# The last sequence's MLP and gated layer in two halves of 256 rows, around gated layer 6's down projection

## The edit

For sequence 3, everything behind the attention is split into two halves of two chunks. On TensorE, the MLP's two halves now stand ahead of gated layer 6's turns and down projection, and gated layer 7's gate and up follow it half by half. On VectorE, the attention sum and its statistics come before the second scale computation of layer 6, both halves' MLP inputs and residuals come before its rounding, and the two halves' MLP sums and inputs for layer 7 come after it and before layer 6's residual sum. GpSimd and ScalarE follow the same order. The MLP and layer 7 use all eight banks; the hidden products of the MLP take three in turn, gate and up of layer 7 four, and the last down projection two, one for each half. The last residual sum and its store are made in two halves too.

```diff
 def spread(x, axis, n):
@@ -269,19 +275,22 @@
             return bank(2 + 2 * q if i == 0 else 6 + q)
 
         def gu_bank(f, c, j):
-            return bank(2 * c + j if f == NFFN - 1 else 6 + j)
+            return bank(2 + 2 * (c % 2) + j if f == LAST_F else 6 + j)
 
         def hT_bank(f, c):
-            return bank(c % 2 if f == NFFN - 1 else 6)
-
-        def down_bank(f):
-            return bank(2 if f == NFFN - 1 else 7)
-
-        def m1_bank(s, j):
-            return bank(j if s == B - 1 else 7 - j % 2)
-
-        def m2_bank(s):
-            return bank(4 if s == B - 1 else 7)
+            return bank(6 + c % 2 if f == LAST_F else 6)
+
+        def down_of(f, c):
+            return bank(c // HC)[:, (c % HC) * P:(c % HC + 1) * P] if f == LAST_F else bank(7)[:, c * P:(c + 1) * P]
+
+        def m1_bank(j):
+            return bank(7 - j % 2)
+
+        def m1_half_bank(h, j):
+            return bank(2 + (h * NJ + j) % 3)[:, 0:HS]
+
+        def half_of(x, s, h):
+            return x[:, s * NT + h * HC:s * NT + (h + 1) * HC]
...
-            for s in range(B):
+            for s in range(LAST):
                 sp.wait_ge(e["x_ready"], B + s + 1)
                 sp.dma_start(x_of(out, s), of(X, s)).then_inc(s_out, 16)
-            sp.wait_ge(s_out, 16 * B)
+            for h in range(HALVES):
+                sp.wait_ge(e["x_ready"], LAST_F + h + 1)
+                sp.dma_start(x_of(out, LAST)[:, h * HC:(h + 1) * HC], half_of(X, LAST, h)).then_inc(s_out, 16)
+            sp.wait_ge(s_out, 16 * (LAST + HALVES))
...
+            def last_attended(h):
+                v.wait_ge(e["wo_done"], NS)
+                v.tensor_tensor(last_xb(h), last_xb(h), in_chunks(bank(5)[:, h * HS:(h + 1) * HS]), ALU.add).then_inc(e["att_ready"], 1)
+                v.wait_ge(e["att_ready"], LAST + h + 1)
+                statistics("mlp", LAST + h, last_xb(h))
+
+            def last_mlp_input(h):
+                v.wait_ge(e["gyT_psum"], LAST)
+                normalise("mlp", LAST + h, last_xb(h), Yg[:, h * HC:(h + 1) * HC], w["g2"], w["be2"]).then_inc(e["gy_ready"], 1)
+
+            def last_residuals(h):
+                v.wait_ge(e["gy_ready"], LAST + h + 1)
+                step(v.tensor_tensor(last_xb(h), last_xb(h), spread(w["mb2"], 1, HC), ALU.add))
+                step(v.tensor_tensor(half_of(X, LAST, h), last_xb(h), half_of(X, LAST, h), ALU.add))
+
+            def last_add_mlp(h):
+                v.wait_ge(e["m2_psum"], LAST + h + 1)
+                v.tensor_tensor(half_of(X, LAST, h), half_of(X, LAST, h), in_chunks(bank(h)[:, 0:HS]), ALU.add).then_inc(e["x3_ready"], 1)
+                v.wait_ge(e["x3_ready"], LAST + h + 1)
+                statistics("ffn", LAST_F + h, half_of(X, LAST, h))
+
+            def last_ffn_input(h):
+                v.wait_ge(e["fyT_psum"], LAST_F)
+                v.wait_ge(e["hq_ready"], NG * LAST_F)
+                y = Yf[:, h * HC:(h + 1) * HC]
+                a, m, b_ = (x[:, at + h * HS:at + (h + 1) * HS] for x, at in ((flat_fm, 0), (flat_fm, S), (flat_fb, 0)))
+                flat = y.rearrange("p c k -> p (c k)")
+                step(normalise("ffn", LAST_F + h, half_of(X, LAST, h), y))
+                scaled_down(step, v, flat, a, P)
+                rounded(step, v, a, m, b_)
+                scaled_up(step, v, a, m, b_, flat, P).then_inc(e["fy_ready"], 1)
+
+            def last_down(h):
+                v.wait_ge(e["hqT_used"], LAST_F * NT + (h + 1) * HC)
+                v.tensor_tensor(half_of(X, LAST, h), half_of(X, LAST, h), in_chunks(bank(h)[:, 0:HS]), ALU.add).then_inc(e["x_ready"], 1)
...
             scales(6, 0)
+            for h in range(HALVES):
+                last_attended(h)
             scales(6, 1)
-            attended(B - 1)
+            for h in range(HALVES):
+                last_mlp_input(h)
+            for h in range(HALVES):
+                last_residuals(h)
             to_grid(6, 0)
-            mlp_input(B - 1)
             to_grid(6, 1)
-            both_residuals(B - 1)
+            for h in range(HALVES):
+                last_add_mlp(h)
+            for h in range(HALVES):
+                last_ffn_input(h)
             down_sum(6)
-            add_mlp(B - 1)
-            ffn_norm(7)
-            ffn_scaled_down(7)
-            ffn_rounded(7)
             scales(7, 0)
             scales(7, 1)
             to_grid(7, 0)
             to_grid(7, 1)
-            down_sum(7)
+            for h in range(HALVES):
+                last_down(h)
...
             scaled(6, 0)
+            for h in range(HALVES):
+                norm_of("mlp", LAST + h, HC)
             scaled(6, 1)
-            norm_of("mlp", B - 1)
             rescaled(6, 0)
             rescaled(6, 1)
-            norm_of("ffn", 7)
+            for h in range(HALVES):
+                norm_of("ffn", LAST_F + h, HC)
             product(7, 0)
             product(7, 1)
...
+            def last_mlp_yT(h):
+                a.wait_ge(e["gyT_psum"], LAST + h + 1)
+                a.copy(YTg[:, h * HS:(h + 1) * HS], bank(h)[:, 0:HS]).then_inc(e["gyT_ready"], 1)
+
+            def last_mlp_hidden(h, j):
+                a.wait_ge(e["m1_psum"], (LAST + h) * NJ + j + 1)
+                a.wait_ge(e["m2_psum"], LAST)
+                a.activation(G[:, j, h * HS:(h + 1) * HS], m1_half_bank(h, j), ACT.Gelu, bias=w["mb1"][:, j:j + 1]).then_inc(e["g_ready"], 1)
+
+            def last_ffn_yT(h):
+                a.wait_ge(e["fyT_psum"], LAST_F + h + 1)
+                a.wait_ge(e["gu_psum"], LAST_F * NT)
+                a.copy(YTf[:, h * HS:(h + 1) * HS], bank(5 + h)[:, 0:HS]).then_inc(e["fyT_ready"], 1)
...
+            for h in range(HALVES):
+                last_mlp_yT(h)
+                for j in range(NJ):
+                    last_mlp_hidden(h, j)
             for c in range(NT):
                 hidden_T(6, c)
-            mlp_yT(B - 1)
-            for j in range(NJ):
-                mlp_hidden(B - 1, j)
-            ffn_yT(7)
-            for c in range(NT):
-                gate_up_out(7, c)
+            for h in range(HALVES):
+                last_ffn_yT(h)
+                for c in range(h * HC, (h + 1) * HC):
+                    gate_up_out(7, c)
             for c in range(NT):
                 hidden_T(7, c)
...
             def gate_up_of(f, c):
-                t.wait_ge(e["fyT_ready"], f + 1)
-                if c and f < NFFN - 1:
-                    t.wait_ge(e["gu_ready"], f * NT + c)
-                elif f and c == 0:
-                    t.wait_ge(e["x_ready"], f)
+                if f < LAST_F:
+                    t.wait_ge(e["fyT_ready"], f + 1)
+                    if c:
+                        t.wait_ge(e["gu_ready"], f * NT + c)
+                    elif f:
+                        t.wait_ge(e["x_ready"], f)
+                else:
+                    t.wait_ge(e["fyT_ready"], f + c // HC + 1)
+                    t.wait_ge(e["g_ready"], (LAST + HALVES) * NJ)
+                    if c >= 2:
+                        t.wait_ge(e["gu_ready"], f * NT + c - 1)
                 for j in range(2):
                     ins = t.matmul(gu_bank(f, c, j)[:, 0:NF], YTf[:, c * P:(c + 1) * P], w_gu[:, j * NF:(j + 1) * NF], start=True, stop=True)
                 ins.then_inc(e["gu_psum"], 1)
...
+                if f == LAST_F:
+                    t.wait_ge(e["fyT_ready"], f + HALVES)
+                    t.wait_ge(e["x_ready"], f)
+                    if c >= 2:
+                        t.wait_ge(e["hqT_ready"], n - 1)
...
             def down(f, c):
                 t.wait_ge(e["hqT_ready"], f * NT + c + 1)
+                if f == LAST_F:
+                    t.wait_ge(e["x3_ready"], LAST + c // HC + 1)
                 for k in range(3):
                     wd = min(P, NF - k * P)
-                    ins = t.matmul(down_bank(f)[:, c * P:(c + 1) * P], hqT[0:wd, c % 2, k * P:(k + 1) * P], w_dn[0:wd, k, :],
+                    ins = t.matmul(down_of(f, c), hqT[0:wd, c % 2, k * P:(k + 1) * P], w_dn[0:wd, k, :],
                                    start=(k == 0), stop=(k == 2))
                 ins.then_inc(e["hqT_used"], 1)
...
+            def last_mlp_yT(h):
+                t.wait_ge(e["gy_ready"], LAST + h + 1)
+                for c in range(HC):
+                    ins = t.transpose(bank(h)[:, c * P:(c + 1) * P], Yg[:, h * HC + c, :], ident)
+                ins.then_inc(e["gyT_psum"], 1)
+
+            def last_mlp_hidden(h, j):
+                i = h * NJ + j
+                t.wait_ge(e["gyT_ready"], LAST + h + 1)
+                if i >= 3:
+                    t.wait_ge(e["g_ready"], LAST * NJ + i - 2)
+                t.matmul(m1_half_bank(h, j), w["w1"][:, j * P:(j + 1) * P], YTg[:, h * HS:(h + 1) * HS], start=True, stop=True)\
+                    .then_inc(e["m1_psum"], 1)
+
+            def last_mlp_out(h):
+                t.wait_ge(e["g_ready"], (LAST + h + 1) * NJ)
+                for c in range(HC):
```

(88 more changed lines are left out.)

## The program it belongs to

```python
x = x + memory(layernorm(x))
x = x + ffn(layernorm(x))
x = x + attention_and_mlp(layernorm(x))
x = x + ffn(layernorm(x))

def attention_and_mlp(x):            # cut
    h = ln(x) * g1 + beta1
    x = x + linear_attention(h) @ wo            # 16 heads of 64
    h2 = ln(x) * g2 + beta2
    return x + (gelu(h2 @ w1 + b1) @ w2 + b2)   # 128 -> 512 -> 128

def ffn(x):                          # fp4_linear quantises x and w in blocks of 16
    h = silu(fp4_linear(x, w_gate)) * fp4_linear(x, w_up)      # 128 -> 352
    return fp4_linear(h, w_down)                               # 352 -> 128
```

## Where the time went without the edit

| | before |
|---|---|
| time, median of 3 runs | 781.3 us (777.54 to 784.89) |
| time of the profiled execution | 784.58 us |
| its span | 782.8 us |
| TensorE busy | 649.0 us (83%) |
| VectorE busy | 510.8 us (65%) |
| ScalarE busy | 294.8 us (38%) |
| GpSimd busy | 227.6 us (29%) |

### Profiler output for the unedited kernel

One profiled execution on the slowest core, in us unless ns is written; L12 is line 12 of the kernel. 1 busy time (PEld: TensorE's weight loads), 2 busy tenths in 40 slices (PEclk: granted clock), 3 DMA queues, 4 the chain that ended last, 5 costly groups with the idle time before them and its releaser, 6 DMA issues.

```text
span 782.8 us, 12049 instructions
## 1 busy us (share of the span) xinstructions
PE 649.0 (83%) x4231; PEld 532.6 (68%) x4231; DVE 510.8 (65%) x1353; ACT 294.8 (38%) x608; POOL 227.6 (29%) x286
## 2 busy tenths in 40 slices
PE   3998798998779767989988998999979969993744
PEld 3677687767758645777776876877868757872523
DVE  4369865466956873886668657875795575738135
ACT  1513324303342223334544374346544644350221
POOL 1167610454571224221222032212230321015022
PEclk9859889757997687999999998999999999996766
DMA  6300000000000000000000000000000000000000
GB/s 165 142 1 2 1 2 0 1 0 1 1 1 1 1 0 1 1 2 1 1 1 1 3 1 1 1 1 1 1 1 15 1 1 1 4 13 0 15 0 13
DMA packets 7393, 7.81 MB, mean 10 GB/s; under 512 B 1190, under 2 KB 6822, under 8 KB 7206
## 3 DMA queue, kind: packets, MB, share of 16 engines
q1 hardware_dynamic: 7334, 7.04, 2.9%
HBM read 5.47 MB, written 1.57 MB: 9 GB/s over the span
## 4 chain that ended last, share of the span: by engine, by line
PE 55%; DVE 29%; issue 8%; ACT 4%; POOL 2%; DMA 0%; POOLq 0%; DVEq 0%; SPq 0%; ACTq 0%
PE PS L1442 5%; PE PS L1519 4%; PE PS L1396 4%; PE PS L1547 3%; PE PS L1489 3%; PE PS L1490 3%; PE PS L1528 3%; DVE LBD L451 3%; DVE fb L341 2%; PE PS L1463 2%; PE PS L1496 2%; PE PS L1558 2%; PE PS L1545 2%; DVE LAT L619 2%; PE PS L1573 2%
## 5 line engine op out<-in xcount | busy, mean ns | idle before, releaser
L619 DVE SCALAR_TENSOR_TENSOR LAT<-PS,LXc 128x512 f32<-128x512 f32 x64 | 41.2, 686 | 74.7 <-ACT LXc L1135 74.7
L1547 PE MATMUL PS<-kT,R 128*128 128x65 f32 x512 | 72.5, 265 | 0.8 <-POOL LBD L953 0.7
L1547 PEld LDWEIGHTS PS<-kT,R 128*128 128x128 f32 x512 | 68.7, 194 | 5.5 <-issue 4.1
L951 POOL TENSOR_TENSOR LBD<-LBD 128x130 f32<-128x130 f32 x32 | 13.3, 415 | 180.8 <-DVE LBD L647 180.8
L640 DVE TENSOR_TENSOR R<-PS,w_a 128x512 f32<-128x512 f32 x64 | 41.1, 683 | 36.1 <-PE PS L1519 36.1
L1067 ACT COPY LTb<-PS 128x256 f32<-128x256 f32 x80 | 28.5, 374 | 86.3 <-PE PS L1381 86.0
L1128 ACT ACTIVATE LXc<-PS 128x512 f32<-128x512 f32 x64 | 38.2, 597 | 60.4 <-PE PS L1489 52.1
L1396 PE MATMUL PS<-LXc,LTb 128*128 128x128 f32 (+1 forms) x384 | 59.9, 304 | 0.0
L1396 PEld LDWEIGHTS PS<-LXc,LTb 128*128 128x128 f32 x384 | 56.7, 223 | 2.5 <-issue 1.2
L1519 PE MATMUL PS<-LAT 64*128 64x128 f32 x512 | 39.7, 297 | 17.3 <-DVE LTb L659 17.3
L875 POOL TENSOR_TENSOR nrstd<-nvar,mhalf 128x4 f32<-128x4 f32 x24 | 24.6, 1025 | 93.0 <-DVE nvar L384 92.9
(11 more groups left out here) (252 smaller groups left out, 1589.3 us busy)
## 6 DMA issues: line engine op xcount, KB each, us to landing
w_b<-pack_b SPq DMA_DIRECT2D x1, 3011.0 KB, 12.9
X<-x SPq DMA_DIRECT2D x4, 256.0 KB, 3.5
y<-X SPq DMA_DIRECT2D x4, 256.0 KB, 2.3
w_a<-pack_a SPq DMA_DIRECT2D x1, 322.5 KB, 4.9
zscr<-pows SPq DMA_DIRECT2D x1, 256.0 KB, 2.0
zscr<-YTf SPq DMA_DIRECT2D x1, 256.0 KB, 2.7
decay_t<-zscr SPq DMA_DIRECT2D x4, 64.0 KB, 2.2
su<-gate SPq DMA_DIRECT2D x1, 176.0 KB
```

Source lines behind the costliest of these rows:

```text
L619: v.scalar_tensor_tensor(to[:, p % 2], bk, 0.0, ex, ALU.max, ALU.add).then_inc(e[n + "_ready"], 1)
L1547: ins = t.matmul(to[:, h * DV:(h + 1) * DV], SC[:, p % 2, c, h, :], VV[:, p % 2, c, h, :], start=(c == 0), stop=True, skip_group_check=True)
```

## Timing with the edit

New time over old: 0.9708, so faster.

| | before | after |
|---|---|---|
| time, median of 4 runs each | 779.42 us | 758.17 us |
| ratio of the times | | 0.9708, 95% interval 0.9663 to 0.9753 |
| profiled execution: time / span | 784.58 / 782.8 us | 761.66 / 759.9 us |
| TensorE busy | 649.0 us (83%) | 638.1 us (84%) |
| VectorE busy | 510.8 us (65%) | 513.9 us (68%) |

The kernel became faster by 2.9%, 22.8 us by the ratio (19.3 to 26.3), where 13 us were forecast. The timed medians lie 21.3 us apart.

What follows compares the result with a forecast made beforehand. The prediction took one serial chain to bound the kernel's end: gate and up 15 us earlier, 2 us back on the way to the second gating product, some 0.5 us returned; 13 us off 781.3 gives 768.5 us, within 763 to 776.

Steps and rivals of the forecast that it cites:

- the forecast's mechanism: Kernel's end: MLP runs while TensorE waited for rounding, down projection runs beside VectorE's layer 7 work; 13 us off.
- One serial chain, TensorE waiting twice: After last attention block: rounding, layer 6's down projection, MLP, then layer 7 run in series; TensorE idles before gate and up.
- The first half of the MLP's input near 714: VectorE after last attention: the attention sum moves about 2 us forward, so half the MLP input is ready near 714.
- The end of the MLP near 726: Last MLP on TensorE: 9.5 us of products plus turns and evictions, ending near 726.
- Gate and up at 737.5: Layer 7's first TensorE products: start 15 us earlier, at 737.5, after VectorE's 11.5 us chain from the MLP sum.
- The down projection, taken at an estimated 11 us: Layer 6's down projection, beside VectorE's chain: at most 14.4 us with waits, estimated 11 without, ending near 737.
- VectorE's way from the MLP's sum: VectorE's chain from the MLP sum to layer 7's gate and up: 11.5 us, leading to 737.5.
- The way from gate and up to the second gating product: Layer 7, TensorE to GpSimd: stretches from 8.9 to an estimated 11 us at clock 0.50, giving 2 us back.
- Half a us from the last sum and store: Kernel's very end: the halved last sum and store return some 0.5 us.
- The three terms: Kernel's tail: gate and up 15 us earlier, 2 us back before the second gating product, 0.5 us returned; sum 13.
- The strongest way to slower: MLP halves at low clock delay down projection past 740, rounding collides with GpSimd: gate and up near 756, 791 us; slower 0.04.
- the clock: TensorE in layer 7's gate and up: granted clock 0.50, as seen in the down projection before, stretching 8.9 to 11 us.

## Looking back

### Why the gain was larger than forecast

The main cause of the measured gain is the order of the work: with the last MLP ahead of layer 6's down projection on TensorE, the other engines following, and nothing taken in halves, the kernel ran at 0.9801 of its time before (0.9748 to 0.9854), and the tail behind the last attention work got 14.8 us shorter of the 19.7 that the whole change brought. The halves alone, in the old order, ran at 0.9940 (0.9905 to 0.9976), 4.6 us in the tail. Both were the forecast's mechanism, but it put the gain at 13 us, too small: the time fell by 22.8 us by the ratio (19.3 to 26.3), 19.7 us of it traced in the tail. About a third of those 19.7 us, by an estimate worked out below, came through TensorE's clock, which the new order raised and the forecast had left where it was.

Point by point, with gate and up for layer 7's first products on TensorE, the second gating product for the work on GpSimd that follows them, and times counted from the start of the reciprocal in layer 6's first scale computation (707.48 us in the trace before, 704.29 after):

- One serial chain, TensorE waiting twice: right. TensorE waited 9.2 us for layer 6's rounding ahead of the down projection, and from the MLP's sum to gate and up 11.5 us passed. The new order put the MLP into the first wait and the down projection into the second.
- The first half of the MLP's input near 714, that is 6.5 us behind the point: measured 7.2. The end of the MLP near 726, that is 18.5: measured 19.1. Right.
- Gate and up at 737.5, that is 30.0 behind the point and 15 us earlier than before: measured 27.3 and 17.7 us. Here two terms were mis-sized, and the earlier start needed both. The down projection, taken at an estimated 11 us, took 7.7. VectorE's way from the MLP's sum was counted in full, 11.5 us; with the halves the first half of the input was ready 5.5 us after the MLP's end, so that TensorE's shorter down projection set the start. With the order alone, at the same high clock, VectorE's way took 11.1 us and gate and up started at 30.8.
- The way from gate and up to the second gating product, to stretch from 8.9 to 11 us: it shrank to 7.4. This term had the wrong sign. Even at 0.50, in a run of the changed kernel with most of the MLP's products left out, it was 9.8.
- Half a us from the last sum and store: right, the rest of the tail went from 21.4 to 20.9 us. The three terms (15, 2.1 and 0.5 us) come to 13.4; the forecast put them at 13.
- The strongest way to slower, in which the MLP at the low clock holds up the down projection beyond 740: did not come. Only the first 3.7 us of the MLP's products were at the low clock, and the down projection began 18.9 us behind the point, 726.4 on the time axis of the kernel before.

The main step that failed is the clock (the other is VectorE's way, priced whole at 11.5 us where a first half was ready 5.5 us after the MLP's end): the forecast took the granted clock of 0.50 from the down projection of the kernel before and laid it on the same instructions in a new place. Before, the down projection came after 9.2 us of waiting and ran at 0.50 (1.2 GHz) to its end. In the changed kernel it comes behind the MLP, whose products brought the clock to 1.00 (2.4 GHz) at 716.4 us, and it stayed there through the down projection and gate and up. The run that cut most of the MLP's products out of the changed kernel shows that this was the cause: over the down projection the clock stayed at 0.50, the down projection took 11.9 us and the way to the second gating product 9.8, against 7.7 and 7.4. Those two differences are 6.6 us; without them the tail would have gained some 13.1 of its 19.7 us, an estimate, and the forecast was 13. That the two agree so well is in part luck. At the low clock gate and up came 12.75 us after the start of the down projection (714.07 to 726.82), which from 18.9 gives 31.7, an estimate, where the forecast had 30.0; and the way to the second gating product was 9.8 where it had 11.

The Trainium skill, "TensorE: Matmul & The Clock Gate", Part 1, section "What's actually happening", puts it as "the default state is throttled, and activity releases the throttle". The traces agree as far as that goes: 0.50 for the MLP's start after 7.6 us without a matmul, 1.00 after 3.7 us of its products. The sentence alone does not tell why the down projection, with TensorE busy in 9.5 of 12 us, ran on at 0.50 in the kernel before and in the run that cut the MLP's products.

Idle work on TensorE did not do the same in the old order. With matmuls of no use in both waits the kernel ran at 0.9965 (0.9929 to 1.0002): the clock fell again as the first down product began, 2.7 us after the fill's end, and only gate and up, behind the second fill, started at the high level (7.4 instead of 8.9 us to the second gating product).

Of the 22.9 us between the two profiled spans, 3.2 lie ahead of the point, in identical code, and are no effect of the change. The measured 758.17 us lie 10.3 below the forecast 768.5: some 7 are the tail's, 1.9 come from the kernel before, which measured 779.42 where the forecast started from 781.3, and the rest, some 1.5, is not traced.

### What to carry to other kernels

Where two independent chains end a kernel, let each fill the other's waits: put the product that is ready first ahead in the program order of the engine that waits, and look which engine is then the longer. The clock read beside the down projection belonged to what ran ahead of it; when a change moves the instruction behind dense matmuls, price it at both levels and let the range hold both. Halving pays where it lets an engine start on a first half that another engine finishes early, here on the way from the MLP's sum through VectorE, and only as far as the other path into the same product (here the down projection) is short too. Cutting a stage in two does not shorten the stage as such: the MLP ended no earlier for it in the old order.

### What was not expected of the hardware

The same turn and down projection, with the same pauses of 0.62 us for ScalarE's copies, ran through at 0.50 in the kernel before (a chunk's products 1.65 us) and through at 1.00 in the changed one (0.94 us); which level it had was set by what came ahead of it. And taking work away from TensorE made a tail longer: with most of the MLP's products gone the tail took 58.3 us instead of 55.6. The last down projection still runs at 0.50 in the changed kernel (745 to 754 us), behind 10.0 us without a matmul; whether it can be had at 1.00 was not tried.
